# Reordering the filling of a software-pipelined graph and expert layer: tile 0's chain, ScalarE's loads, first gates

### Which function is being tuned?

```python
def _L0_gnn_ref(x, adj, eps, W1, b1, W2, b2):
    aggregated = jnp.einsum('bnm,bmd->bnd', adj, x)
    h = (1.0 + eps) * x + aggregated
    h = jax.nn.relu(h @ W1 + b1)
    return h @ W2 + b2

def _L0_ffn_ref(features, ...):
    rh = jax.nn.relu(features @ router_w1 + router_b1)
    expert_logits = jax.nn.softmax(rh @ router_w2 + router_b2, axis=-1)
    top_w, top_i = jax.lax.top_k(expert_logits, TOP_K)          # 2 of 6
    routing_weights = jax.nn.softmax(top_w, axis=-1)
    h1 = jax.nn.relu(jnp.einsum('bsd,edh->bseh', features, expert_w1) + expert_b1)
    h2 = jax.nn.relu(jnp.einsum('bseh,ehf->bsef', h1, expert_w2) + expert_b2)
    expert_out = jnp.einsum('bsef,efo->bseo', h2, expert_w3) + expert_b3
    sel = jnp.take_along_axis(expert_out, top_i[:, :, :, None], axis=2)
    return jnp.sum(sel * routing_weights[..., None], axis=2)

x = x + _L0_gnn_ref(_layernorm(x), adj, ...)
x = x + _L0_ffn_ref(_layernorm(x), ...)
```

### What does the change do?

It touches the lists ahead of the loop and the loads. SyncE issues `load_x(0)` between the two parts of tile 1's rows, loads only two quarters of tile 3's adjacency, and does `write_gates(0)` and two `read_gates` ahead of those. ScalarE runs one activation whose result nothing reads, loads the other quarters of tiles 2 and 3 one at a time between its copies, and does tile 0's second layernorm ahead of tile 2's first. GpSimd, VectorE and TensorE have tile 0's steps (`rsqrt2(0)`, `h_lo(0)`, `less_max`, `top_two`, the experts) moved forward, and `ln1_stats(4)` goes to the end of VectorE's filling, behind `ln2_stats(1)`.

```diff
--- before.py
+++ after.py
@@ -54,6 +54,7 @@
         ident = sb("ident", [P, P])
         eps_eye = sb("eps_eye", [P, Q, 32])
         eps_col = sb("eps_col", [P, 1])
+        no_use = sb("no_use", [P, 1])
         ln_eps = sb("ln_eps", [P, 1])
         half_neg = sb("half_neg", [P, MB])
         numbers = sb("numbers", [P, E])
@@ -345,8 +346,10 @@
                 if t < F32_TILES:
                     for part in range(ROW_PARTS[t]):
                         load_first_rows(sp, t, (2, 3), part)
+                        if t == 1:
+                            load_x(0)
                 else:
-                    load_adj(sp, t, (2, 3) if t == F32_TILES else range(Q))
+                    load_adj(sp, t, (2, 3) if t < 4 else range(Q))
 
             def load_weights():
                 sp.wait_ge(s_clear, 4)
@@ -375,18 +378,19 @@
             load_rw1()
             reload_adj(1)
             load_x_perm(2)
-            load_x(0)
             load_e3()
             load_x_perm(3)
             reload_adj(2)
             load_x(1)
+            load_x_perm(4)
+            write_gates(0)
+            read_gates(0, 0)
+            read_gates(0, 1)
+            reload_adj(3)
+            read_gates(0, 2)
             load_x(2)
-            load_x_perm(4)
-            reload_adj(3)
             load_x_perm(5)
-            write_gates(0)
             load_x(3)
-            read_gates(0, 0)
 
             for i in range(0, NT + 2):
                 reload_adj(i + 4)
@@ -485,37 +489,36 @@
                                  (e1_lo[:, :, :], e1_raw, e1_hi[:, :, :]),
                                  (e2_lo[:, :, :], e2_raw, e2_hi[:, :, :]))[i]
                 nc.gpsimd.tensor_tensor(lo, whole, hi.bitcast(F32), ALU.subtract).then_inc(s_wlo, 1)
-
             add_diagonal(0, 0)
             rsqrt_first()
             add_diagonal(0, 1)
+            weight_low(0)
             add_diagonal(1, 0)
-            weight_low(0)
             add_b2(0)
-            rsqrt1(2)
             add_diagonal(1, 1)
             rsqrt2(0)
             weight_low(1)
+            rsqrt1(2)
             weight_low(2)
+            xn_low(2)
             rsqrt1(3)
-            xn_low(2)
             add_diagonal(2, 0)
             add_diagonal(2, 1)
+            adj_low(2, 0)
             weight_low(3)
-            add_b2(1)
-            adj_low(2, 0)
+            adj_low(2, 1)
             h1_low(0, 0)
             xn_low(3)
-            adj_low(2, 1)
             adj_low(2, 2)
+            add_b2(1)
+            adj_low(2, 3)
             rsqrt1(4)
-            add_b2(2)
-            adj_low(2, 3)
+            h1_low(0, 2)
             add_diagonal(3, 1)
-            h1_low(0, 2)
             add_diagonal(3, 0)
             adj_low(2, 4)
             adj_low(2, 5)
+            add_b2(2)
             rsqrt2(1)
 
             for i in range(0, NT):
@@ -745,7 +748,6 @@
             dve.wait_ge(s_setup, SETUP + 1)
             v_.tensor_scalar(eps_eye[:, :, :].rearrange("p q j -> p (q j)"), ident[:, :], eps_col[:, 0:1],
                              None, ALU.mult).then_inc(s_eye, 1)
-
             ln1_stats(0)
             ln1_stats(1)
             first_variance()
@@ -758,33 +760,32 @@
             transpose_adj(0, 5)
             transpose_adj(0, 6)
             transpose_adj(0, 7)
+            h_lo(0)
             transpose_adj(1, 0)
             transpose_adj(1, 1)
-            h_lo(0)
             transpose_adj(1, 2)
             transpose_adj(1, 3)
-            ln1_stats(2)
             residual(0)
             ln2_stats(0)
+            ln1_stats(2)
             transpose_adj(1, 4)
-            ln1_stats(3)
             transpose_adj(1, 5)
             transpose_adj(1, 6)
             transpose_adj(1, 7)
+            x_lo(0)
+            ln1_stats(3)
             split_bias_terms()
-            x_lo(0)
+            less_max(0)
             transpose_adj(2, 0)
             transpose_adj(2, 1)
+            h_lo(1)
+            top_two(0)
             transpose_adj(2, 2)
-            transpose_adj(2, 3)
-            h_lo(1)
-            less_max(0)
-            ln1_stats(4)
-            top_two(0)
-            transpose_adj(2, 4)
-            h1_low(0, 1)
             gate_parts(0)
             turn_gates(0)
+            h1_low(0, 1)
+            transpose_adj(2, 3)
+            transpose_adj(2, 4)
             copy_bias_terms()
             transpose_adj(2, 5)
             transpose_adj(2, 6)
@@ -792,6 +793,7 @@
             residual(1)
             transpose_adj(2, 7)
             ln2_stats(1)
+            ln1_stats(4)
 
             for i in range(0, NT + 1):
                 transpose_adj(i + 3, 0)
@@ -945,6 +947,10 @@
                 nc.scalar.activation(h1e[:, e % 2, :], z1[e % 2][:, :], ACT.Relu, bias=eb1_col[:, e:e + 1]) \
                     .then_inc(s_h1e, 1)
 
+            def reload_adj_quarter(t, q):
+                act.wait_ge(s_tp, (t - 1) * MB)
+                load_adj(act, t, (q,))
+
             def weight_high(i):
                 act.wait_ge(s_wraw[i], 16)
                 hi, whole = ((W1_hi[:, :], W1_raw), (rw1_hi[:, :], rw1_raw), (e1_hi[:, :, :], e1_raw),
@@ -959,47 +965,52 @@
             for part in range(ROW_PARTS[1]):
                 load_first_rows(act, 1, (0, 1), part)
             load_e1(act)
+            act.wait_ge(s_setup, 3)
+
+            nc.scalar.activation(no_use[:, :], ln_eps[:, :], copy)
+            weight_high(0)
+            reload_adj_quarter(2, 0)
+            h_hi(0)
             load_e2(act)
-            act.wait_ge(s_tp, MB)
-            load_adj(act, 2, (0, 1))
-            weight_high(0)
-            h_hi(0)
             h1(0, 0)
             h1(0, 1)
-            moments1(2)
+            reload_adj_quarter(2, 1)
             weight_high(1)
             weight_high(2)
+            moments2(0)
+            offset2(0)
+            norm2(0)
+            moments1(2)
+            offset1(2)
+            norm1(2)
+            x_hi(0)
+            xn_high(2)
+            router_hidden(0)
+            moments1(3)
+            h_hi(1)
+            exp_logits(0)
+            offset1(3)
+            reload_adj_quarter(3, 0)
+            reload_adj_quarter(3, 1)
+            adj_high(2, 0)
             weight_high(3)
-            offset1(2)
-            moments2(0)
-            norm1(2)
-            offset2(0)
-            xn_high(2)
-            moments1(3)
-            norm2(0)
-            offset1(3)
-            x_hi(0)
-            h_hi(1)
+            expert_h1(0, 0)
             norm1(3)
-            router_hidden(0)
-            adj_high(2, 0)
             adj_high(2, 1)
-            expert_h1(0, 0)
-            exp_logits(0)
-            adj_high(2, 2)
+            exp_difference(0)
+            h1(1, 0)
             xn_high(3)
             expert_h1(0, 1)
-            moments1(4)
-            exp_difference(0)
+            h1(1, 1)
+            adj_high(2, 2)
             adj_high(2, 3)
             expert_h1(0, 2)
-            h1(1, 0)
-            h1(1, 1)
-            offset1(4)
             adj_high(2, 4)
             expert_h1(0, 3)
+            moments1(4)
+            offset1(4)
+            adj_high(2, 5)
             norm1(4)
-            adj_high(2, 5)
             xn_high(4)
             adj_high(2, 6)
             adj_high(2, 7)
@@ -1197,7 +1208,6 @@
             gin2(0)
             aggregate(1, 0)
             aggregate(1, 1)
-            sum_biases()
             aggregate(1, 2)
             aggregate(1, 3)
             aggregate(1, 4)
@@ -1205,22 +1215,23 @@
             aggregate(1, 6)
             aggregate(1, 7)
             xn2_transposed(0)
-            bias_terms_in_rows()
+            sum_biases()
             router1(0)
             expert1(0, 0)
             logits(0)
+            gin1(1, 0)
             expert1(0, 1)
+            gin1(1, 1)
+            bias_terms_in_rows()
             aggregate(2, 0)
-            gin1(1, 0)
             expert2(0, 0)
-            gin1(1, 1)
+            gin2(1)
+            aggregate(2, 1)
             expert1(0, 2)
+            expert2(0, 1)
             expert1(0, 3)
             expert1(0, 4)
-            aggregate(2, 1)
-            expert2(0, 1)
             aggregate(2, 2)
-            gin2(1)
             aggregate(2, 3)
             expert1(0, 5)
             aggregate(2, 4)
```

### What did one profiled run look like?

How to read it: one execution, slowest core, us unless ns; L and a number is a source line. 1 busy time by engine, 2 the same in 40 slices (tenths; PEclk the granted TensorE clock), 3 DMA queues, 4 the chain that set the end, 5 groups by cost and what they waited for, 6 DMA issues and landing times.

```text
span 441.5 us, 8039 instructions
## 1 busy us (share of the span) xinstructions
PE 419.2 (95%) x2482; PEld 364.4 (83%) x2482; DVE 350.6 (79%) x1034; ACT 319.3 (72%) x751; POOL 306.0 (69%) x266
## 2 busy tenths in 40 slices
PE   6678969999999999999999999999999999999996
PEld 6666647888888889888888889888888889887886
DVE  5646969988897989898897988898897987656743
ACT  0047977797879788797969789697969786566551
POOL 2137997997987969696987969696987957512221
PEclk9959999999999999999999999999999999999999
DMA  7998969949768785969676786859676242141451
GB/s 219 276 250 160 212 134 228 215 150 202 211 150 194 187 191 167 183 179 207 194 163 180 181 168 189 194 172 209 199 157 162 99 102 97 31 145 32 143 182 42
DMA packets 72103, 74.57 MB, mean 169 GB/s; under 512 B 9544, under 2 KB 65628, under 8 KB 72060
## 3 DMA queue, kind: packets, MB, share of 16 engines
q1 hardware_dynamic: 66834, 69.85, 64.2%
q10 hardware_dynamic: 5226, 4.21, 3.9%
HBM read 69.25 MB, written 4.78 MB: 168 GB/s over the span
## 4 chain that ended last, share of the span: by engine, by line
PE 84%; SPq 5%; POOL 4%; DMA 3%; ACT 3%; DVE 1%; issue 1%; ACTq 0%
PE bank L1149 20%; PE bank L1042 18%; PE bank L1044 17%; PE bank L1043 17%; PE bank L1089 6%; DMA x_perm<-x 3%; PE bank L1112 3%; SPq L266 2%; PE bank L1096 2%; POOL adj_lo L463 2%; PE bank L1158 1%; SPq L258 1%; POOL h1e_lo L470 1%; PE bank L1058 1%; SPq L367 1%
## 5 line engine op out<-in xcount | busy, mean ns | idle before, releaser
L463 POOL TENSOR_TENSOR adj_lo<-adjT,adj_hi 128x512 fp32r<-128x512 f32 x112 | 144.3, 1299 | 12.1 <-ACT adj_hi L835 11.9
L470 POOL TENSOR_TENSOR h1e_lo<-h1e,h1e_hi 128x512 fp32r<-128x512 f32 x48 | 63.0, 1313 | 79.5 <-ACT h1e L945 79.5
L1149 PE MATMUL bank<-e_sb,h2e 128*128 128x128 f32 x768 | 99.4, 276 | 0.0
L944 ACT ACTIVATE h1e_hi<-bank,bias_cols 128x512 fp32r<-128x512 f32 x96 | 65.7, 684 | 45.8 <-PE bank L1044 45.4
L1149 PEld LDWEIGHTS bank<-e_sb,h2e 128*128 128x128 f32 x768 | 94.3, 192 | 3.2
L662 DVE SCALAR_TENSOR_TENSOR h2e<-bank,neg_eb,gate_all 128x512 f32<-128x512 f32 x96 | 70.6, 736 | 13.3 <-DMA gate_all<-gate_rows 8.0
L580 DVE STREAM_TRANSPOSE adjT<-raw 128x512 f32<-128x512 f32 x112 | 73.8, 685 | 3.3 <-POOL adj_lo L463 3.3
L835 ACT ACTIVATE adj_hi<-adjT 128x512 fp32r<-128x512 f32 x112 | 68.3, 628 | 0.0
L945 ACT ACTIVATE h1e<-bank,bias_cols 128x512 f32<-128x512 f32 x96 | 65.5, 683 | 0.0
L1042 PE MATMUL bank<-adj_hi,xn_lo 128*128 128x512 f32 x112 | 46.8, 418 | 3.7 <-POOL adj_lo L463 3.5
L652 DVE TENSOR_TENSOR h1e_lo<-h1e,h1e_hi 128x512 fp32r<-128x512 f32 x48 | 41.4, 863 | 7.1 <-ACT h1e L945 6.9
(11 more groups left out here) (119 smaller groups left out, 808.1 us busy)
## 6 DMA issues: line engine op xcount, KB each, us to landing
raw<-adj SPq DMA_DIRECT2D x54, 512.0 KB, 9.2
gate_all<-gate_rows SPq DMA_DIRECT2D x48, 512.0 KB, 5.5
x<-x SPq DMA_DIRECT2D x16, 256.0 KB, 2.8
y_out<-y SPq DMA_DIRECT2D x16, 256.0 KB, 5.8
x_perm<-x SPq DMA_DIRECT2D x60, 64.0 KB, 3.1
raw<-adj ACTq DMA_DIRECT2D x8, 128.0 KB, 5.0
raw<-adj SPq DMA_DIRECT2D x8, 128.0 KB, 5.4
raw<-adj ACTq DMA_DIRECT2D x4, 256.0 KB, 8.1
```

Source lines behind the costliest of these rows:

```text
L463: nc.gpsimd.tensor_tensor(adj_lo[:, n % SLOTS, :], adjT[:, n % RING, :], adj_hi[:, n % SLOTS, :].bitcast(F32), ALU.subtract).then_inc(s_ad ...
L470: nc.gpsimd.tensor_tensor(h1e_lo[:, e % 2, :], h1e[:, e % 2, :], h1e_hi[:, e % 2, :].bitcast(F32), ALU.subtract).then_inc(s_h1lo["pool"], 1)
L944: nc.scalar.activation(h1e_hi[:, e % 2, :], z1[e % 2][:, :], ACT.Relu, bias=eb1_col[:, e:e + 1])
L1149: last = mm(acc[:, n], h2e[:, e % 2, n], e3_sb[:, e, :], start=(e == 0 and k == 0), stop=False, skip_group_check=True)
```

### What were the times without the change?

| what | value |
|---|---|
| time, median of 3 | 443.96 us (442.53 to 446.89) |
| profiled execution: its own time / its span | 443.32 us / 441.5 us |
| busy: TensorE, VectorE, ScalarE, GpSimd | 95%, 79%, 72%, 69% |
| `adj_low` L463 on GpSimd, mean of one | 1299 ns, x112 |
| `transpose_adj` L580 on VectorE, mean of one | 685 ns, x112 |
| `adj_high` L835 on ScalarE, mean of one | 628 ns, x112 |
| `h1_low` L470 on GpSimd, mean of one | 1313 ns, x48 |
| adjacency load on SyncE, 512 KB, issue to landing | 9.2 us |
| gate read, 512 KB, issue to landing | 5.5 us |

### What did the forecast say?

TensorE is full from 100 us on, so the filling, fed by GpSimd, sets the end. Terms sum to +4.1 us at `adj_low(2,6)`, less about 1 us won back: about 3 us slower, 447.0 us, range 440.5 to 451.

### What happened to the run time?

Slower: a run takes 3.7% more time than it did.

The changed kernel took 462.37 us (median of 4 runs, 458.85 to 466.91) against 443.65 us for the kernel before (median of 4 runs, 442.53 to 446.89). The ratio is 1.0371, with a 95% interval of 1.0276 to 1.0466: slower, and outside the range that was forecast. The profiled execution took 458.85 us and its span is 457.0 us, 15.5 us above the 441.5 us of before.

A forecast was written before the change was run, and what follows sets the result against it.

The forecast's parts named there:

- The end moves by what the filling delivers, and the step to watch is GpSimd's first low part in the loop: Before 100 us: TensorE is full afterwards, so the filling sets the end; watch when `adj_low(2,6)` starts, 63.1 us before.
- The sign of the whole, slower: Whole kernel: about 3 us slower, 447; chance 0.35 for slower by over 1%, 0.52 for within 1%.
- Tile 3's diagonal may wait about 1 us: GpSimd's `add_diagonal(3,1)`: SyncE's half of tile 3's adjacency stands behind the gates, so it may wait, +1 us.
- the forecast's other terms: GpSimd up to `adj_low(2,6)`: -1 tile 2's landing, +1.3 transpose and copy, +3.3 tile 4's moments, -0.5 idle.
- The step for tile 4's mean now waits, +3.3: GpSimd's `rsqrt1(4)` waits for `ln1_stats(4)`, which VectorE does after `transpose(2,7)`, freed only by `adj_low(2,3)`: +3.3 us.
- Tile 2's adjacency lands 1 us earlier: Start of GpSimd's dense stretch, 41.4 us before: with x(2) loaded later, tile 2's adjacency lands earlier, -1 us.
- Tile 2's first low part now waits 1.3 us for a transpose and a copy: GpSimd's `adj_low(2,0)` follows the diagonal directly and waits for a transpose and a copy (0.69 + 0.63): +1.3 us.
- The sum: Delay at GpSimd's first loop step: -1 + 1.3 + 3.3 - 0.5 + 1 = +4.1 us.
- Tile 0's chain gets faster, but does not set the end: Tile 0 ahead of the loop: the router may start some 8 us earlier (estimate), but that does not set the end.
- TensorE wins back about 1 us of idle afterwards: TensorE after GpSimd's first loop step: about 1 us of idle can be won back, taken off the +4.1.

### Why was the prediction wrong?

The main cause of the slowdown is that loads were put behind a store that had to wait, on one list that is worked off in order. SyncE's list now had the write of tile 0's gates ahead of half of tile 3's adjacency and of x(2). VectorE had the gates ready only at 53.6 us, so SyncE issued nothing for 12.5 us, the DMA engines ran dry from about 49 us on, and the adjacency half went out at 59.0 us and landed at 69.7; the kernel before had issued it at 42.7. GpSimd's list, which feeds TensorE the low parts, could not pass the step that needed it. With only this part of the change in the old kernel, it took 459.2 us against 444.0 (ratio 1.034, interval 1.028 to 1.040); the whole change took 460.4 against 443.7 (1.037, 1.028 to 1.047).

The Trainium skill's page "DMA: Bandwidth & Descriptors", section "Anatomy of one DMA — SWDGE (gpsimd) path", says that a semaphore wait happens on the issuing sequencer before dispatch and that the DMA engines themselves never wait. This case's trace agrees: while SyncE's list waits, the DMA engines' busy share between 49 and 56 us is 0.02, and 0.94 in the same stretch of the kernel before.

Point by point:

- *The end moves by what the filling delivers, and the step to watch is GpSimd's first low part in the loop.* Right. That step moved from 63.1 to 75.7 us, +12.6, and the span grew by 15.5; TensorE was full from 100 us on in both kernels. The sign of the whole, slower, was right too.
- *Tile 3's diagonal may wait about 1 us, as half of the tile's adjacency is loaded behind the gates.* This is the step that failed. The 4.5 us from gate write to first read was right, but no time was put to the start of that write, nor to the landing behind two 512 KB gate reads. Measured, the write started at 53.6 us and the half landed 10.7 us after its issue. GpSimd waited 3.5 us, and that was only what stuck out behind a wait of 6.25 us for the statistics of tile 4, which stands ahead of it. With these statistics moved forward alone, it waited 8.6 us at this place and the kernel still took 460.6. In the old order, with nothing to hide under, it waited 14.9 us. The trace of the kernel before had the numbers for a better size. The write at 54.6 us, 4.5 us to the first read and 9.2 us of landing put the half at about 68.3 us. GpSimd had both diagonals behind it at 59.7 us (the rows stand below this list); done one right after the other they would start near 58.3, and 3.1 us later by the forecast's other terms, so the wait is about 7 us (estimate) and not 1. That alone would have put the forecast at 453 us, outside its own range; each of the misses below alone would have left it inside.
- *The step for tile 4's mean now waits, +3.3.* The mechanism was right and the size wrong: 6.25 us. From the start of the freed transpose to that step it took 3.45 us, close to the forecast, but the transpose started 2.8 us after GpSimd had freed it: VectorE stood 1.7 us for ScalarE's output of expert 3, then did that low part and the residual first.
- *Tile 2's adjacency lands 1 us earlier.* Wrong: GpSimd could start on it at 42.6 instead of 41.4 us, and in four more kernels with the new order, where it was also waiting for the data, at 43.3 to 44.7. In the changed kernel and in the one before, the last to land was one of SyncE's two quarters, and these went out at 25.3 instead of 23.6 us. Whether that is the cause was not tried.
- *Tile 2's first low part now waits 1.3 us for a transpose and a copy.* Right: 1.49 us. Two more waits for copies, 0.87 and 0.21 us, were not in the sum.
- *The sum.* The forecast had +4.1 us at the loop's first GpSimd step. Measured: +1.25 for tile 2's landing, 1.49 + 0.87 + 0.21 for copies, 6.25 for the statistics, 3.52 for tile 3's adjacency, less 0.5 us of old idle time and 0.5 us of shorter busy time: +12.6.
- *Tile 0's chain gets faster, but does not set the end.* Half right. The router's first matmul started at 38.3 instead of 43.7 us (8 us earlier was the estimate), TensorE's pause before the first dense layer shrank from 4.2 to 1.3 us, and that layer ran with matmuls of 0.39 us instead of 0.63. But the gates, the end of this chain, were ready only 1 us earlier (53.6 instead of 54.6), and as the load of tile 3 now stood behind them, this chain did set the end: the chain that ended last runs from VectorE's gates through their write and reads to the load.
- *Overlapping waits.* Both waits stand in GpSimd's list, and the second shows only what sticks out behind the first. Counted from tile 2's diagonal to the loop's first GpSimd step, the changed kernel took 33.1 us; with the load order alone undone 29.6, with the statistics alone undone still 33.1, with both 26.1 (kernel times 458.1, 460.6, 454.1, against 460.4). So the late load hid the whole of the statistics' wait, and the statistics hid 5 of the 8.6 us of the load's. A part that costs 15 us when put in alone gave back 3.5 us at this step, and 2.3 us in time, when taken out alone.
- *TensorE wins back about 1 us of idle afterwards.* Wrong way: from GpSimd's step to the end of the span 2.9 us were added, and TensorE's busy time grew by 2.6 us over the whole span. After the 11.8 us pause behind 60.6 us the granted clock was 0.50 (1.2 GHz) until about 81 us, and a 512-column matmul took 0.63 us instead of 0.39. The forecast left this cost out. The Trainium skill's "TensorE: Matmul & The Clock Gate", section "What's actually happening", has the idle array fall back to 1.2 GHz, and the trace agrees.

GpSimd's second diagonal of tile 3 and the low parts behind it, in the kernel before:

```profile
58.98 0.72 POOL L436 TENSOR_TENSOR raw<-raw,eps_eye 128x256 f32<-128x256 f32 x1
59.67 2.51 POOL L463 TENSOR_TENSOR adj_lo<-adjT,adj_hi 128x512 fp32r<-128x512 f32 x2
```

With both waits removed, 10 us over the kernel before remained (454.1 us). A smaller load caught in the same way is part of it: x(2), also issued behind the gates, held GpSimd for 1.1 us there, and for 3.1 us once tile 2's steps were put first (455.8 us). With that load ahead of the gates as well the kernel took 451.7 us against 446.2 (ratio 1.0125, interval 1.005 to 1.020). The last 5 us are not settled. At GpSimd's first loop step 4.7 us are left (67.9 instead of 63.1), and its trace shows tile 2's landing 2.5 us later and 3.3 us of waits for blocks that VectorE transposes behind the gate steps; no run took these out one by one. Nor was the late statistics step put into the old kernel alone, so what it costs by itself is not shown.

### What carries over to other kernels?

A list that issues DMAs in order is a resource like an engine: before a transfer that waits for late data is moved up, look up when that data is ready and what stands behind it, and compare with the time at which those loads went out before. In a software pipeline with in-order lists, find for the bottleneck's feeder the wait that ends last, and expect that removing one of two overlapping waits shows only the part that stuck out; undo them singly and together before judging either. Where the landing of an earlier load shifts from one kernel to the next, as here by up to 2 us, count a step's start from that landing before comparing two kernels.

### What did the runs show of the hardware that was not expected?

A pause in TensorE's work cost more than its length where half clock followed it. The kernel before paused for 4.2 us until 24.1 us and ran matmuls of 0.63 us behind it. The changed kernel paused there for only 1.3 us and kept 0.39 us, but paused for 4.9 us until 46.0 and for 11.8 us until 72.4, and was at 0.63 us behind both. Over the whole run the granted clock was 0.974 instead of 0.988, and TensorE was busy 2.6 us longer with the same 2482 matmuls. The length of the pause alone did not decide it: the changed kernel with tile 3's load and tile 4's statistics put back paused for 2.53 us until 66.6 and ran at 0.63 us behind it, and with tile 2's steps first as well it paused for 2.55 us until 64.7 and ran at 0.39.

The load of two 512 KB quarters landed 10.7 us after issue although the DMA engines had been idle for several microseconds before: the two 512 KB gate reads had been issued 0.9 us ahead of it and a third right behind. The two quarters took 8.1 and 10.2 us from their own issue; with this load put back ahead of the gates, at 43.3 us, they took 5.8 and 7.8.
